# Three maximum products of a row tile issued back to back in one unit, in place of one product per unit

## The chip, the cores and the metric

The kernel runs on the 8 cores of one Trainium2 chip. Each core computes 4 of the 32 batches by itself; the weights are repeated on every core and the cores exchange nothing. The time of a run is that of its slowest core, in microseconds. A profile shows one execution on its slowest core, here core 2.

## What is computed

Two layers, each of them a gated cross-attention followed by a gated feed-forward part. x is 32 x 100 x 128, the context 32 x 1444 x 96; 16 heads of 8 channels.

```python
x = x + tanh(g_xattn[0]) * attention0(layernorm(x), ctx)   # 16 heads, softmax over 1444 keys
x = x + tanh(g_ffn[0])   * experts0(layernorm(x))          # 16 gated experts, causal attention inside a batch
x = x + tanh(g_xattn[1]) * attention1(layernorm(x), ctx)
x = x + tanh(g_ffn[1])   * experts1(layernorm(x))          # 8 experts, top 2, and a shared one
```

The softmax is the exact one: from the scores of each (head, query) row a value near the row's maximum over the 1444 keys is subtracted before the exponential. The kernel finds these maxima with a separate set of matrix products, and the change is about the place of those.

## The kernel before

**Passes, steps, units.** A pass is the attention of one batch in one layer; there are 8. The program is software-pipelined over steps -2 to 8. Step j runs the main part of pass j, prepares the keys and queries of pass j+2, finds the maxima of pass j+1 (and, late in the step, the first of pass j+2), and finishes pass j-1. A step has 48 units (12 tiles of keys by 4 groups of 4 heads). After step 8 a separate part, `mixture_of_experts`, does experts1; it is not touched.

**Main part of a unit.** TensorE computes the scores (line 1034, two matmuls of 200 columns in bf16), into one of 3 PSUM buffers; ScalarE takes the exponential (line 629); TensorE multiplies the result with the values (line 1048, 16 small matmuls a unit), in runs of four units, in every fourth unit.

**The maximum products.** The 1600 (head, query) rows of a pass are 13 tiles of 128 rows (12.5, padded). The 1444 keys are cut into thirds of 484, 480 and 480. For each tile there are three products in fp32r, all with the same stationary operand, the tile's 128 columns of `Qm` (line 954): DIFF (the third `k_r` part holds key third 2 minus key third 1), PLAIN (third 0) and BASE (third 1). ScalarE turns DIFF into `over` = max(DIFF, 0) (line 609). VectorE reduces PLAIN to a maximum (line 714) and takes the maximum of BASE + `over` (line 718), which covers the other two thirds. After the 39th product VectorE joins the two columns of maxima (`mmax`, line 722), TensorE transposes them (T, line 958), VectorE splits them into three bf16 parts (lines 732 to 736), and SyncE takes them by two DMAs into the rows of `Qp` that subtract them from the next pass's scores.

**Slots.** Everything on TensorE other than scores and values goes through one ring of 4 PSUM banks, the slots: a user (a letter and a number) takes the slot of the user 4 places ahead of it in the list, and TensorE waits in `fill` until that one has been read (`slot_read`). M are the products of pass j+1 (27 a step, tiles 4 to 12), N those of pass j+2 (12 a step, tiles 0 to 3), K the key projection, V the values, X and Q the queries, T the transposed maxima, O, A, W the end of the pass before, and the letters with F or R are the pieces of the two feed-forward parts that fit here.

**What sets the order.** No scheduler: each user has a unit, TensorE, ScalarE and VectorE all walk through the units in order and handle a unit's users in the same sequence, and each engine runs its queue in order. The maximum products get their units in `_slot_users` (line 107), the others from the table `OTHERS` (line 97). VectorE also works off chains of small operations (norms, gating, query parts), two of them at the end of each unit. The kernel before gives each product a unit of its own, from unit 0 to 33 for M and from 39 to 47 for N, with a doubling here and there.

```python
NSLOT = 4
M_START, M_END, T_AT, N_START = 0, 33, 38, 39
LAG = 3
RUN = 4
```

SyncE's queue (`pack`, line 437) copies the queries and the keys of the next pass from DRAM into `Qp` and `Kp` at the start of each step: 12 DMAs of 12.5 KB and then 6 of 361 KB.

Of the kernel before, what the change touches and what calls it, by code (L numbers as in the profile page):

```python
# [45 lines left out]
UNITS = KT * QUADS  # L46
CUT = [0, 484, 964, NK]
NTH = len(CUT) - 1
# [11 lines left out]
EARLY = 12  # L60
# [31 lines left out]
M_START, M_END, T_AT, N_START = 0, 33, 38, 39  # L92
# [13 lines left out]

def _slot_users():
    late = MAXES - EARLY
    users = [(M_START + n * (M_END - M_START) // (late - 1), "M", EARLY + n) for n in range(late)]
    users += [(N_START + n * (UNITS - N_START) // EARLY, "N", n) for n in range(EARLY)]  # L110
    return [(kind, i, at) for at, kind, i in sorted([*users, *OTHERS], key=lambda u: u[0])]


# [10 lines left out]
WEIGHED_AT = [[u for u in range(UNITS) if _weighed_at(u) == s] for s in range(2 * UNITS)]  # L124

USERS = _slot_users()
STEPS = range(-2, PASSES + 1)

# [1272 lines left out]
```

## Time and profile before

| | us |
|---|---|
| median of 3 runs | 557.79 (557.75 to 570.83) |
| profiled execution, its own time | 559.62 |
| span of its slowest core (2) | 557.8 |
| spans of the 8 cores | 547.1 to 557.8 |
| steps 0 to 7 on core 2 | 44.3, 48.8, 62.4, 61.0, 55.4, 57.1, 42.3, 28.4 |
| before step 0 | 65.5 |
| after the last scores | 92.6 |

The steps' limits are the starts of their first scores. How to read the profile: a page gives the busy time of the engines and groups of instructions; the queries behind it give the instructions in order of time, what each idle stretch ended with ("<-" names the releaser; "issue" means that the engine waited for nothing that the profile shows), and sums for chosen stretches. PEclk or "granted clock" is the share of TensorE's full 2.4 GHz that the chip granted; a single moment has either 1.0 (2.4 GHz) or 0.5 (1.2 GHz).

### The profile page before, as it was taken

To read this page: it belongs to the slowest core of one execution; us is meant where nothing else is said; L and a number is where in the kernel's file an instruction comes from. 1 tells how busy PE (TensorE), PEld (TensorE's weight loads), DVE (VectorE), ACT (ScalarE), POOL (GpSimd) and SP (SyncE) were. 2 spreads that over 40 slices of the span, in tenths; PEclk is the share of its full clock that TensorE was granted. 3 is DMA by queue.
4 is the path that set the end of the run, shared out by engine and by line. 5 is a ranking of instruction groups with operands and counts; after the bars stand their busy time and mean duration, and the time that the engine had idled before them with its cause. 6 is when DMAs were issued, how large, how long until landed. Compare 5 with 4: busy or idle time off the path is not lost. (4 is left out here: it accounts for less than half of the span.)

```text
span 557.8 us, 13874 instructions; the slowest of 8 cores (547.1 to 557.8 us)
## 1 busy us (share of the span) xinstructions
PE 449.4 (81%) x5222; PEld 332.1 (60%) x5222; DVE 353.0 (63%) x980; ACT 304.1 (55%) x692; POOL 152.9 (27%) x127
## 2 busy tenths in 40 slices
PE   2594389898798779969798979868995885499996
PEld 0352256666576657747586758656663553387774
DVE  3899286886947576366838783847761315776663
ACT  0352276785566466447656765647773675354331
POOL 1718070261404222150406040602000002344410
PEclk9996697997899897998899989989997898569999
DMA  8739667266039302660059005900591950000000
GB/s 167 226 91 132 118 87 84 91 91 82 2 99 115 47 2 91 88 81 4 21 120 119 5 23 110 126 4 3 127 123 15 317 153 1 1 1 1 1 0 16
DMA packets 19753, 41.63 MB, mean 75 GB/s; under 512 B 11807, under 2 KB 12863, under 8 KB 18791
## 3 DMA queue, kind: packets, MB, share of 16 engines
q1 hardware_dynamic: 19687, 40.73, 41.3%
q8 instruction: 43, 0.70, 0.6%
q14 instruction: 23, 0.19, 0.2%
HBM read 30.82 MB, written 9.77 MB: 73 GB/s over the span
## 5 line engine op out<-in xcount | busy, mean ns | idle before, releaser
L629 ACT ACTIVATE probs<-scores 128x400 f32<-128x400 f32 (+1 forms) x384 | 177.5, 507 | 112.7 <-PE scores L1034 111.6
L954 PE MATMUL slot<-k_r,Qm 128*128 128x480 f32 (+1 forms) x312 | 144.5, 499 | 10.5 <-DVE k_r L698 4.7
L1034 PE MATMUL scores<-Qp,Kp 99*128 99x200 bf16 (+1 forms) x768 | 127.1, 265 | 11.7 <-DMA Qp<-mscr 8.6
L714 DVE TENSOR_REDUCE mx<-slot 128x1 f32<-128x484 f32 x104 | 68.4, 657 | 88.3 <-PE slot L954 87.9
L1048 PE MATMUL o_ps<-probs,V 128*9 128x100 f32 (+1 forms) x3072 | 91.6, 262 | 19.3 <-issue 19.3
L1034 PEld LDWEIGHTS scores<-Qp,Kp 99*128 99x128 bf16 (+1 forms) x768 | 62.3, 107 | 59.4 <-issue 33.5
L1048 PEld LDWEIGHTS o_ps<-probs,V 128*9 128x9 f32 (+1 forms) x3072 | 65.6, 94 | 39.5 <-issue 28.9
L954 PEld LDWEIGHTS slot<-k_r,Qm 128*128 128x128 f32 x312 | 63.3, 210 | 23.3 <-DVE mx L718 9.4
L609 ACT ACTIVATE over<-slot 128x480 f32<-128x480 f32 x104 | 60.1, 578 | 21.4 <-PE slot L954 21.2
L718 DVE CUSTOM_DVE_ANT_0 over<-slot,over 128x480 f32<-128x480 f32 x104 | 67.7, 651 | 3.3 <-PE slot L954 2.9
L504 POOL TENSOR_TENSOR key_space<-key_space 128x480 f32<-128x480 f32 (+1 forms) x24 | 26.6, 1110 | 125.1 <-DVE key_space L702 125.1
L517 POOL TENSOR_TENSOR Qm<-q,columns 128x1600 fp32r<-128x1600 f32 x8 | 23.0, 2872 | 129.0 <-DVE q L745 129.0
L943 PE MATMUL slot<-ctx,wkv 96*128 96x480 f32 (+1 forms) x48 | 26.2, 634 | 11.1 <-PEq L394 11.1
L948 PE MATMUL slot<-wkv,ctx 96*128 96x128 f32 (+1 forms) x192 | 32.9, 298 | 2.4 <-DVE mx L714 2.4
L1196 ACT ACTIVATE silu<-clip 128x400 f32<-128x400 f32 x33 | 17.7, 536 | 29.1 <-DVE clip L1245 28.9
L948 PEld LDWEIGHTS slot<-wkv,ctx 96*128 96x128 f32 (+1 forms) x192 | 30.5, 207 | 5.0 <-DVE mx L714 3.0
L571 ACT ACTIVATE V<-slot 128x256 f32<-128x256 f32 (+1 forms) x48 | 18.8, 392 | 21.1 <-PE slot L948 21.0
L509 POOL TENSOR_TENSOR key_space<-key_space 128x480 bf16<-128x480 f32 (+1 forms) x24 | 28.7, 1196 | 1.9
L1161 PE MATMUL y_ps<-hT,key_space 128*128 128x400 f32 x64 | 27.2, 511 | 0.0
L506 POOL TENSOR_TENSOR key_space<-key_space 128x480 bf16<-128x480 f32 (+1 forms) x24 | 27.1, 1129 | 0.0
L1258 DVE TENSOR_TENSOR hT<-silu,up_ps 128x400 f32<-128x400 f32 x29 | 16.5, 569 | 11.0 <-PE up_ps L1079 8.2
L549 POOL TENSOR_TENSOR xT_lo<-xg,xT_hi 128x100 fp32r<-128x100 f32 x4 | 1.6, 400 | 78.8 <-ACT xT_hi L637 78.8
(217 smaller groups left out, 642.6 us busy)
## 6 DMA issues: line engine op xcount, KB each, us to landing
Kp<-kscr SPq DMA_DIRECT2D x48, 361.0 KB
kscr<-key_space SPq DMA_DIRECT2D x8, 1083.0 KB, 5.4
expert_space<-in_f_wgu SPq DMA_DIRECT2D x1, 4096.0 KB, 16.9
ctx<-in_ctxT SPq DMA_DIRECT2D x4, 541.5 KB, 15.3
expert_space<-in_f_w SPq DMA_DIRECT2D x1, 2048.0 KB, 19.8
Qp<-qscr SPq DMA_DIRECT2D x96, 12.5 KB
qscr<-qs SPq DMA_DIRECT2D x8, 75.0 KB, 2.8
rows<-in_rows SPq DMA_DIRECT2D x1, 266.0 KB, 9.3
```

The costliest lines, as they stand in the source:

```text
L504: nc.gpsimd.tensor_tensor(kr[:, third], k32[:, third], ks[:, 0, third], ALU.subtract).then_inc(k_res, 1)
L506: nc.gpsimd.tensor_tensor(ks[:, 1, third], k32[:, third], ks[:, 0, third], ALU.subtract).then_inc(k_res, 1)
L509: nc.gpsimd.tensor_tensor(ks[:, 2, third], kr[:, third], ks[:, 1, third], ALU.subtract).then_inc(k_split, 1)
L609: done = nc.scalar.activation(over[:, (MT * j + tile) % 2, :], src[:, 0:NPAIR], ACT.Relu)
L629: nc.scalar.activation(probs[0:w, n % NP_], scores[0:w, n % NE, 0:QW], ACT.Exp).then_inc(exped, 1)
L714: now_read(nc.vector.tensor_reduce(mx[:, 0, i:i + 1], src[:, 0:CUT[1]], AX.X, ALU.max), step, kind, n)
L718: now_read(nc.vector.tensor_tensor_reduce(more, src[:, 0:NPAIR], more, 1.0, -3.0e38, ALU.add, ALU.max, mx[:, 1, i:i + 1]), step, kind, n)
L948: last = nc.tensor.matmul(slot[0:KW[t], c:c + D], ctx_sb[:, j % B, KS[t]:KS[t] + KW[t]], wv_sb[:, j // B, :], start=True, stop=True)
L954: last = nc.tensor.matmul(slot[:, 0:CUT[part + 1] - CUT[part]], rounded(Qm[:, j % 2, cols(i // NTH, P)]), rounded(k_r[:, j % 2, CUT[part]: ...
L1034: last = nc.tensor.matmul(scores[0:KW[n], unit % NE, cols(a, 2 * NQ)], Kp[0:ROWS + SH, nb, g, KS[n]:KS[n] + KW[n]], Qp[0:ROWS + SH, nb, co ...
L1048: last = nc.tensor.matmul(o_ps[32 * a:32 * a + HD + 1, cols(q, NQ)], V[0:KW[n], j % 2, n, 4 * q + a, :], probs[0:KW[n], unit % NP_, cols(a ...
L1161: nc.tensor.matmul(y_ps[:, 0:TOK], sdn if e == E else wdn[:, e, c, :], hT[:, k % NB, :], start=(k == 0), stop=(k == NC - 1)).then_inc(down ...
```

## The change

Only `_slot_users` changes. A row tile is placed as a whole: its three products get the same unit. The 9 tiles of M stand in units 0, 4, 8, 12, 16, 20, 24, 28 and 33, the 4 of N in units 39, 41, 43 and 45. Number, operands and sequence of the products stay. Since a slot is given by the place in the list of users, the ring's neighbours change too.

```diff
 def _slot_users():
     late = MAXES - EARLY
-    users = [(M_START + n * (M_END - M_START) // (late - 1), "M", EARLY + n) for n in range(late)]
-    users += [(N_START + n * (UNITS - N_START) // EARLY, "N", n) for n in range(EARLY)]
+    tiles, first = late // NTH, EARLY // NTH
+    users = [(M_START + tile * (M_END - M_START) // (tiles - 1), "M", EARLY + NTH * tile + n) for tile in range(tiles) for n in range(NTH)]
+    users += [(N_START + tile * (UNITS - N_START) // first, "N", NTH * tile + n) for tile in range(first) for n in range(NTH)]
     return [(kind, i, at) for at, kind, i in sorted([*users, *OTHERS], key=lambda u: u[0])]
```

**Place 1: TensorE in units 8 to 11 of step 3.** 954 (955 in the new file) are the maximum products, 1034 the scores, 1048 the values, 943 the keys, 974 the output projection W, 1009 the transposed expert inputs FM. Before:

```order
L1034 MATMUL scores<-Qp,Kp 128x200 x2
L954 MATMUL slot<-k_r,Qm 128x484
L1004 MATMUL slot<-v,prT 100x64
L1034 MATMUL scores<-Qp,Kp 128x200 x4
L954 MATMUL slot<-k_r,Qm 128x480
L943 MATMUL slot<-ctx,wkv 128x480
L1034 MATMUL scores<-Qp,Kp 128x200 x2
L954 MATMUL slot<-k_r,Qm 128x480
L974 MATMUL slot<-wqo,headsT 100x128
L1009 MATMUL slot<-ident,expert_space 128x100 x4
L1048 MATMUL o_ps<-probs,V 9x100 x16
```

Now:

```order
L1035 MATMUL scores<-Qp,Kp 128x200 x2
L955 MATMUL slot<-k_r,Qm 128x480
L955 MATMUL slot<-k_r,Qm 128x484
L955 MATMUL slot<-k_r,Qm 128x480
L1005 MATMUL slot<-v,prT 100x64
L1035 MATMUL scores<-Qp,Kp 128x200 x4
L944 MATMUL slot<-ctx,wkv 128x480
L1035 MATMUL scores<-Qp,Kp 128x200 x2
L975 MATMUL slot<-wqo,headsT 100x128
L1010 MATMUL slot<-ident,expert_space 128x100 x4
L1049 MATMUL o_ps<-probs,V 9x100 x16
```

Three products stand together in unit 8, and the units 9 to 11 have none. VectorE at the same place, first before, then now (880/881 multiplies out the expert pairs, 701/702 and 698 round the keys, 769/771 add the attention to x):

```order
L714 TENSOR_REDUCE mx<-slot 128x1
L880 TENSOR_TENSOR expert_space<-slot,rwd 100x1024
L701 CAST k_r<-key_space 128x480
L702 CAST key_space<-key_space 128x480
L718 ISA over,mx<-slot,over 128x480
L718 ISA mx 128x1
L769 TENSOR_TENSOR gated<-slot,rows 100x128
L771 SCALAR_TENSOR_TENSOR x_sb<-gated,tg,x_sb 100x128
L698 TENSOR_TENSOR k_r<-key_space 128x480
L702 CAST key_space<-key_space 128x480
L714 TENSOR_REDUCE mx<-slot 128x1
```

```order
L715 TENSOR_REDUCE mx<-slot 128x1
L719 ISA over,mx<-slot,over 128x480
L719 ISA mx 128x1
L881 TENSOR_TENSOR expert_space<-slot,rwd 100x1024
L702 CAST k_r<-key_space 128x480
L703 CAST key_space<-key_space 128x480
L770 TENSOR_TENSOR gated<-slot,rows 100x128
L772 SCALAR_TENSOR_TENSOR x_sb<-gated,tg,x_sb 100x128
L699 TENSOR_TENSOR k_r<-key_space 128x480
L703 CAST key_space<-key_space 128x480
L715 TENSOR_REDUCE mx<-slot 128x1
```

The second reading of a tile moved from behind the multiplication of the pairs and two roundings to the front of them.

**Place 2: TensorE in units 28 to 30 of step 3**, where the queries of pass j+2 are made: 961 (X) transposes, ScalarE copies the result, 964 (Q) multiplies it. Before, then now:

```order
L1034 MATMUL scores<-Qp,Kp 128x200 x2
L961 MATMUL slot<-ident,xq 128x100
L1034 MATMUL scores<-Qp,Kp 128x200 x2
L954 MATMUL slot<-k_r,Qm 128x480
L1034 MATMUL scores<-Qp,Kp 128x200 x2
L954 MATMUL slot<-k_r,Qm 128x480
L964 MATMUL slot<-xqT,wqo 128x100
```

```order
L1035 MATMUL scores<-Qp,Kp 128x200 x2
L955 MATMUL slot<-k_r,Qm 128x480
L955 MATMUL slot<-k_r,Qm 128x484
L955 MATMUL slot<-k_r,Qm 128x480
L962 MATMUL slot<-ident,xq 128x100
L1035 MATMUL scores<-Qp,Kp 128x200 x4
L965 MATMUL slot<-xqT,wqo 128x100
```

Between X and Q there were two units' scores and two maximum products; the two products are gone from between them.

**Place 3: TensorE in units 38 to 42 of step 3**, from T (958) on; 984 are the transposed expert inputs FT. Before, then now:

```order
L958 MATMUL slot<-ident,mmax 13x128
L1034 MATMUL scores<-Qp,Kp 128x200 x2
L954 MATMUL slot<-k_r,Qm 128x480
L954 MATMUL slot<-k_r,Qm 128x484
L1048 MATMUL o_ps<-probs,V 9x100 x16
L1034 MATMUL scores<-Qp,Kp 82x200 x2
L954 MATMUL slot<-k_r,Qm 128x480
L984 MATMUL slot<-ident,expert_space 128x100 x4
L1034 MATMUL scores<-Qp,Kp 82x200 x2
L954 MATMUL slot<-k_r,Qm 128x480
L1034 MATMUL scores<-Qp,Kp 82x200 x2
L954 MATMUL slot<-k_r,Qm 128x484
```

```order
L959 MATMUL slot<-ident,mmax 13x128
L1035 MATMUL scores<-Qp,Kp 128x200 x2
L955 MATMUL slot<-k_r,Qm 128x480
L955 MATMUL slot<-k_r,Qm 128x484
L955 MATMUL slot<-k_r,Qm 128x480
L1049 MATMUL o_ps<-probs,V 9x100 x16
L1035 MATMUL scores<-Qp,Kp 82x200 x2
L985 MATMUL slot<-ident,expert_space 128x100 x4
L1035 MATMUL scores<-Qp,Kp 82x200 x2
L955 MATMUL slot<-k_r,Qm 128x480
L955 MATMUL slot<-k_r,Qm 128x484
L955 MATMUL slot<-k_r,Qm 128x480
```

The second tile's BASE product, the last row here, stands in unit 41; it stood in unit 42.

## Rows read from the trace of the kernel before

**Rows 1.** Sums by stretch, core 2; the first row names the columns.

```profile
core 2: us, PE busy (x) PEld busy (x) DVE busy (x) ACT busy (x) POOL busy (x), PEclk, DMA share, GB/s
0.00:65.50 65.50, 31.94 (x97) 18.10 (x98) 45.45 (x109) 16.89 (x34) 27.63 (x30) 0.88 0.75 144
...
221.00:282.00 61.00, 51.44 (x677) 39.70 (x672) 39.56 (x120) 35.31 (x84) 17.06 (x14) 0.94 0.38 61
...
436.80:465.20 28.40, 23.44 (x470) 16.14 (x466) 7.56 (x35) 20.46 (x52) 0.40 (x1) 0.94 0.59 183
```

**Rows 2.** Who TensorE waited for: us in total, times, longest us.

```profile
PE slot L958 <- DVE mmax L722: 20.0, 7, 5.9
PE o_ps L1048 <- issue: 19.3, 5, 7.6
...
PE scores L1034 <- DMA Qp<-mscr: 8.6, 1, 8.6
...
PE slot L1014 <- DVE mx L714: 3.1, 4, 0.8
PE slot L1009 <- DVE mx L718: 3.0, 4, 0.7
...
PE slot L971 <- DVE mx L718: 2.0, 4, 0.5
...
PE slot L964 <- ACT xqT L577: 1.0, 1, 1.0
```

**Rows 3.** TensorE in order of time, step 0: start, us, instruction, [idle before].

```profile
107.52 0.68 PE L954 MATMUL slot<-k_r,Qm 128*128 128x480 f32 x2
108.04 0.34 PE L1034 MATMUL scores<-Qp,Kp 99*82 99x200 bf16 x2
108.16 0.46 PE L954 MATMUL slot<-k_r,Qm 128*128 128x484 f32 x1
108.46 0.34 PE L1034 MATMUL scores<-Qp,Kp 99*82 99x200 bf16 x2
...
112.23 0.52 PE L1034 MATMUL scores<-Qp,Kp 99*128 99x200 bf16 x4
112.53 0.47 PE L954 MATMUL slot<-k_r,Qm 128*128 128x484 f32 x1
```

**Rows 4.** SyncE in order of time, at the start of step 3.

```profile
220.07 8.33 SPq L448 DMA_DIRECT2D Qp<-qscr  x12
```

**Rows 5.** Sums by stretch in step 3; columns as in the first group.

```profile
240.00:244.00 4.00, 3.25 (x51) 2.47 (x51) 3.93 (x7) 2.61 (x7) 3.57 (x4) 1.00 0.99 116
...
248.00:252.00 4.00, 1.19 (x30) 0.95 (x29) 0.00 (x0) 0.00 (x0) 0.00 (x0) 0.94 0.00 0
252.00:256.00 4.00, 4.00 (x35) 3.35 (x38) 2.80 (x12) 2.64 (x7) 0.00 (x0) 0.64 0.02 4
```

**Rows 6.** DMA queues from 247 to 251 us: packets, MB, share.

```profile
q8 instruction: 1, 0.02, 2.5%
```

**Rows 7.** TensorE in order of time, step 3.

```profile
250.81 0.90 PE L1048 MATMUL o_ps<-probs,V 128*9 128x100 f32 x27 [3.85 <-issue]
...
271.60 0.27 PE L958 MATMUL slot<-ident,mmax 128*13 128x128 f32 x1 [2.82 <-DVE mmax L722]
...
276.07 0.69 PE L954 MATMUL slot<-k_r,Qm 128*128 128x484 f32 x2
```

**Rows 8.** VectorE in order of time, step 3.

```profile
266.42 2.79 DVE L788 SCALAR_TENSOR_TENSOR mask<-chosen,idle,mask 100x16 f32<-100x16 f32 x1
...
271.26 0.18 DVE L722 TENSOR_REDUCE mmax<-mx 128x13 f32<-128x26 f32 x1
...
275.58 0.64 DVE L718 CUSTOM_DVE_ANT_0 over<-slot,over 128x480 f32<-128x480 f32 x1
```

**Rows 9.** GpSimd in order of time, step 3.

```profile
266.32 2.86 POOL L517 TENSOR_TENSOR Qm<-q,columns 128x1600 fp32r<-128x1600 f32 x1 [19.29 <-DVE q L745]
```

**Rows 10.** Weight loads of the maximum products: ns min/median/max.

```profile
L954 PEld LDWEIGHTS slot<-k_r,Qm x312: 186/190/338, 22.9 to 415.9; 128*128 128x128 f32 x156
```

## The prediction

> **What bounds the kernel now.** I read the sums by stretch first, then who TensorE waited for, then three places in order of time. The steps are TensorE's: in step 3 it is busy 51.44 of 61.00 us, VectorE 39.56, ScalarE 35.31 [rows 1]. The last main step, with no maximum product, no keys and no expert work, takes 28.40 us. So the products matter, but only where TensorE's own pace sets the time, and two waits in every full step cut the steps into pieces.
>
> The first is the wait that the trace calls "issue", 19.3 us in five pieces [rows 2]. In step 3 TensorE stops among the value products and resumes at 250.81 after 3.85 us [rows 7]; from 248 to 252 VectorE, ScalarE and GpSimd do nothing at all [rows 5], so no engine is late. What is left is the one packet of the "instruction" queue that passes between 247 and 251 us [rows 6], just after the data DMAs, which filled the 16 DMA engines to 0.99 from 240 to 244 [rows 5]. I read it so: TensorE's next piece of program lies in the DMA engines behind the copies of the next pass's queries and keys. SyncE starts these at 220.07 [rows 4], so the wait ends 30.7 us later, whatever TensorE did in between. Afterwards the granted clock is 0.64 over 252 to 256 [rows 5]: part of it at 1.2 GHz.
>
> The second is T, which waits for the joined maxima: 20.0 us in seven pieces [rows 2], 2.82 us in step 3 [rows 7]. There VectorE is late: a tiny operation takes it 2.79 us from 266.42 [rows 8] while GpSimd spreads the queries over `Qm` from 266.32 for 2.86 us [rows 9]; the last readings and `mmax`, at 271.26 [rows 8], queue behind it.
>
> Ahead of step 0, 65.50 us, VectorE is busy 45.45 and TensorE 31.94 [rows 1], and the end is a DMA, 8.6 us [rows 2].
>
> **Part 1, the distance of products.** In the ring of step 0, a lone product is followed by scores 0.30 us after its start (108.16 to 108.46), and starts 0.12 after the scores ahead of it; two units of scores with no product between them hold the next product off 0.30 instead of 0.12 (112.23 to 112.53), so a unit of scores is 0.18 [rows 3]. The lone product costs 0.30 + 0.12 - 0.18 = 0.24 us. Two neighbours need 0.52 (107.52 to 108.04) where one needs 0.30, so the joined one costs 0.22; other reading errors of 0.01 to 0.02 allow 0.21 against 0.25. I take 0.03 us saved, with 0.00 and 0.04 as ends. A tile has two joined products: 0.06 us. There are 104 tiles, 6.2 us if all counted (0 to 8.3). My reason is the weight load ahead of each product, 190 ns [rows 10], which scores of 0.18 cover less well than a product of 0.22.
>
> The Trainium skill, "TensorE: Matmul & The Clock Gate", section "Back-to-back issue gap", gives an isolated matmul a spacing of N/2.4 + 2.5 ns, an estimate of 202 ns for 480 columns beside any neighbour. By that alone part 1 would be zero. The 0.24 and 0.22 us [rows 3] speak for a small difference, but they are near the reading error.
>
> Where does it count? 17 of the 104 tiles lie ahead of step 0 (4 N, then 9 M and 4 N), under a DMA's wait: nothing. In steps 0 to 5, 13 tiles each: those of units 0, 4, 8 and 12 lie ahead of the program wait, whose end the DMAs set: nothing. The one of unit 33 lies between Q and T, where VectorE is late: nothing. Eight remain (16, 20, 24, 28, and four N), 0.48 us a step; in step 6 all nine lie ahead of the wait. Steps 0 and 1 have short program waits or none on this core, so up to five more tiles each may count; I leave these in the range. Sum: 6 x 0.48 = 2.9 us gained (0 to 4.5).
>
> **Part 2, readings that move on VectorE.** Today FM waits for the reading of a BASE product (3.0 us, four times), FO for that of a PLAIN one (3.1 us, four times), A for another (2.0 us, four times) [rows 2]. By the new ring FM takes the slot of a product three units old, FO that of a DIFF product, which ScalarE reads, and A that of the keys, again ScalarE. So up to 8.1 us of waits go, 2.0 in each of steps 2 to 5. But all of them lie ahead of the program wait in the same step: what is late next is the program, and the wait named "issue" grows by the same 2.0 us. Step 4 shows no such wait now and has perhaps 1 us of room. I count 0; the other end is 8.1 us gained.
>
> **Part 3, X and Q.** Between them stood two units of scores and two products, 2 x 0.18 + 2 x 0.24 = 0.84 us; now 0.36. In this time X must end, ScalarE relieve `over` of its DIFF product and copy `xqT`. Where nothing at all stood between them TensorE waited 1.0 us [rows 2], so the new wait is between 0 and 1.0 - 0.36 = 0.6. I take 0.2 in each of six steps: 1.2 us lost (0 to 3.8). What depends on Q (queries, GpSimd, the late VectorE, T) starts no later for it, since the products that stood ahead of Q are gone from there too.
>
> **Part 4, after T.** The third product of unit 41 takes the slot of the third of unit 39. VectorE read that one in 275.58 + 0.64 = 276.22, 4.6 us after T's start at 271.60 [rows 7, 8], because the splitting of the maxima and of the queries stands ahead. TensorE came to the two products of unit 42 at 276.07 [rows 7], the second some 0.2 later; without one unit of scores it comes to the third product of unit 41 at about 276.1. So the wait is about 0.1 us: nothing. What covers it is TensorE's slow clock in these 4 us; without that cover the bill is rival C.
>
> **Part 5, the clock.** Longer program waits in four steps mean, now and then, a longer stretch at 1.2 GHz. From 252 to 256 a clock of 0.64 cost 0.36 x 4.00 = 1.4 us [rows 5]. I take one such piece: 1.4 us lost (0 to 5.6).
>
> **Sum.** -2.9 + 0 + 1.2 + 0 + 1.4 = -0.3 us on the profiled execution's 559.62: 559.3. The median of the runs shown lies 1.8 us lower (557.79); I forecast **557.0**, rounding towards the gain of steps 0 and 1. All of the work (number of products, their sizes, DMAs, exponentials, readings) is as before.
>
> **The rivals.**
> - **B, the gains arrive.** The program wait is not bound to the DMAs but to TensorE's place in the program; then parts 1 and 2 both count: 6.2 x 87/104 = 5.2 and 8.1, less 1.2: 12.1 us, 546 us. For it: the same waits of 0.7 us recur in four steps. Against: the wait's end sits just behind the DMA load, and the steps without it are the shorter ones. 10%.
> - **C, slower: the burst overtakes VectorE.** A tile's two readings are 0.64 us each [rows 8], in a row on one engine, while TensorE makes a tile's three products in 0.24 + 2 x 0.22 = 0.68. If TensorE reaches unit 41 at full clock, some 3.0 us after T (0.68 for the first burst, 5 units of scores at 0.18, a run of values, two more products), it waits 4.6 - 3.0 = 1.6 us, and a further 1.4 for the clock if that wait slows it: 3.0 us in six steps, 18 us: 575. It decides from the point where TensorE needs under 4.6 us from T to the third product of unit 41. Against: the clock is slow there precisely because T waited. 12%.
> - **D, colder clock.** Bursts and pauses in turn leave TensorE in slow stretches that it does not have now. One extra piece of 1.4 us in each of the seven steps with maximum products: 9.8 less the gain of part 1: 565. 13%. The Trainium skill, same page, section "A second HAM failure mode: psum-queue depth-cycling", speaks against this change: short idles between groups of products that take turns in PSUM banks can make the clock swing. The step 3 sums show 1.00 through such short waits at 240 to 244 [rows 5], so I do not give it more.
> - **E, nothing happens.** The joined product costs what the lone one does, the waits only change places: 558 to 560. 20%, inside my forecast's own range.
>
> My forecast, with part 1 real but mostly absorbed, has 45%, from 554 to 560.
>
> **The numbers.** A measurement here tells about 2% (11 us) from no change. Faster by that needs B with some help from the other ends (below 546.6): 0.06. Slower (above 568.9) is C and a little of D: 0.12. Within: 0.82. The range takes in most of B and all of D and leaves out the far end of C: 546 to 567.
>
> **What would show it.** Right: TensorE's waits for VectorE at FM, FO and A gone or under 0.3 us, the "issue" waits grown by 1 to 2 us each in steps 2, 3 and 5 and ending as long after SyncE's first `Qp` copy as before; T's waits still near 2.8; steps 2 to 5 each within 1.5 us of now; a wait at Q of 0 to 0.6. Joined products 0.21 to 0.22 us apart. Wrong: new waits at the products of units 41 and 43 (C), a granted clock lower by 0.02 or more over steps 0 to 6 (D), or "issue" waits unchanged in length while the steps are shorter by 2 us (B).

## The result and the profile after

The changed kernel took **563.93 us** (median of 4 runs, 563.48 to 564.81), the kernel before 557.77 in the same session. The ratio is 1.0136, 95% interval 1.0105 to 1.0166. So it is slower by 1.4%: less than the 2% that the prediction called a change, but clear of the measurement's uncertainty. The forecast was 557.0, a small gain.

Here and below the ratios leave disturbed executions out, which the medians do not, so a ratio is not quite the quotient of two medians. The slowest core of one execution moves by some us between executions, so I also use the mean of the eight cores' spans over the runs compared: 551.4 us before (16 runs, mean granted clock 0.9123), 558.2 after (4 runs, 0.8989). The 16 runs are those of session 1 of the experiments, as no core spans are on record for the kernel before in the result's own session; in the two later sessions the same mean is 551.8 and 552.0, so between sessions it moves by 0.6 us. If every us at a clock c is counted as having lost 1 - c, before lost 551.4 x 0.0877 = 48.4 us and after 558.2 x 0.1011 = 56.4. These 8.0 us are as much as the whole difference of 6.8 us and more, but they are a bound and not a price: clock lost while TensorE waits costs nothing, and part of it lies outside the changed steps (below).

Spans and granted clocks of the changed kernel's profiled execution (its own time was 563.48 us):

```profile
core 0: 561.7 us, clock 0.892
...
die 0 (median of its cores): 558.3 us, clock 0.896
die 1 (median of its cores): 559.8 us, clock 0.899
```

The same of the kernel before:

```profile
die 0 (median of its cores): 553.9 us, clock 0.910
die 1 (median of its cores): 551.2 us, clock 0.913
```

Sums by stretch of the changed kernel, core 0: ahead of step 0, steps 3 and 4, the last main step; columns as in [rows 1].

```profile
0.00:65.10 65.10, 32.21 (x97) 18.20 (x97) 46.77 (x109) 17.18 (x34) 27.66 (x30) 0.86 0.72 144
218.40:280.00 61.60, 51.81 (x680) 40.21 (x672) 41.90 (x119) 35.78 (x85) 17.05 (x14) 0.92 0.42 62
280.00:340.90 60.90, 52.42 (x676) 40.49 (x673) 41.76 (x119) 36.14 (x85) 17.05 (x14) 0.92 0.39 64
441.40:468.90 27.50, 23.26 (x470) 16.18 (x466) 7.56 (x35) 20.60 (x52) 0.40 (x1) 0.94 0.59 191
```

Step 4 of the kernel before, core 2:

```profile
282.00:337.40 55.40, 49.58 (x677) 38.36 (x674) 39.60 (x121) 35.39 (x84) 17.06 (x14) 0.97 0.41 66
```

The stretch ahead of step 0 and the last step are as in [rows 1]. Step 3 is 0.6 us longer, and step 4 stands out: 60.90 us where it was 55.40, the clock 0.92 where it was 0.97. These are two different cores; in the mean of the eight cores step 4 grew by 2.8 us (55.6 to 58.4) and step 3 by 0.9.

Who TensorE waited for in the changed kernel, answering [rows 2] (the lines are one further down):

```profile
PE o_ps L1049 <- issue: 24.4, 6, 7.8
PE slot L959 <- DVE mmax L723: 20.9, 7, 6.2
...
PE slot L955 <- DVE mx L715: 5.3, 4, 2.5
...
PE slot L978 <- DVE fxn L269: 3.6, 3, 1.7
...
PE slot L1010 <- DVE expert_space L881: 2.3, 4, 0.6
PE slot L965 <- ACT xqT L578: 2.0, 5, 1.0
PE slot L962 <- DVE xq L269: 1.0, 4, 0.3
...
PE slot L1015 <- ACT expert_space L603: 0.9, 4, 0.2
```

The waits for VectorE's readings ahead of FM, FO and A (8.1 us) are gone or small: 2.3 and 0.9 us remain, for other releasers. Against that the program waits grew from 19.3 us in five pieces to 24.4 in six, T's by 0.9, and those of Q (2.0) and X (1.0) are there. One more wait is new, and the prediction does not name it: FX (line 978), the transposed input of the feed-forward part in unit 19, waits 3.6 us for VectorE in three pieces. Before it was

```profile
PE slot L977 <- DVE fxn L268: 0.6, 1, 0.6
```

In the mean of the cores, steps 0 to 7, it is 4.2 us where it was 0.8. This takes back more than half of what the waits ahead of FM, FO and A gave up.

SyncE's first `Qp` copy and the program wait behind it, in steps 3 and 4 of the changed kernel (core 0, in order of time; SyncE's rows first):

```profile
217.74 8.33 SPq L449 DMA_DIRECT2D Qp<-qscr  x12
...
279.38 8.84 SPq L449 DMA_DIRECT2D Qp<-qscr  x12
```

```profile
247.07 1.34 PE L1049 MATMUL o_ps<-probs,V 128*9 128x100 f32 x25 [4.59 <-issue]
...
311.10 1.00 PE L1049 MATMUL o_ps<-probs,V 128*9 128x100 f32 x17 [2.33 <-issue]
```

The first ends 29.3 us after its copies began, the second 31.7; before it was 30.7 [rows 4, 7]. TensorE came earlier (24.7 us after the copies in step 3, 26.9 before), and had to wait for the same end: 4.59 us in place of 3.85. In step 4 it now comes early enough to meet a wait that it had missed. Sums of the changed kernel around that one:

```profile
307.00:311.00 4.00, 0.82 (x17) 0.42 (x16) 1.79 (x11) 1.17 (x4) 0.00 (x0) 0.90 0.07 8
311.00:315.00 4.00, 3.90 (x29) 2.91 (x30) 1.52 (x5) 1.58 (x3) 0.00 (x0) 0.50 0.01 4
```

After the wait TensorE runs at 1.2 GHz for the whole of the next 4 us. In the mean of the eight cores the time at 1.2 GHz in steps 0 to 7 rose from 56.3 to 69.1 us, which is 6.4 us of lost clock; outside these steps it rose by 5 us more, where the change touches little. By thirds of steps 0 to 5 (16 units each) it went from 7.9 to 12.9 us, from 19.6 to 20.9 and, around and behind T, from 14.7 to 22.5.

### The profile page after: what moved, and what is told of

Read it like the earlier page. It is cut to its first block and busy times, and to the rows that moved or that the text cites. A ratio compares the mean times of both kernels' runs of the same rounds, so it can differ in the third digit from the quotient of the medians.

```text
span 561.7 us, 13875 instructions; the slowest of 8 cores (555.6 to 561.7 us)
## 1 busy us (share of the span) xinstructions
PE 450.0 (80%) x5222; PEld 334.8 (60%) x5222; DVE 365.4 (65%) x980; ACT 305.3 (54%) x692; POOL 152.7 (27%) x127
## 5 line engine op out<-in xcount | busy, mean ns | idle before, releaser
L1035 PE MATMUL scores<-Qp,Kp 99*128 99x200 bf16 (+1 forms) x768 | 116.6, 265 | 10.0 <-DMA Qp<-mscr 7.0
L955 PE MATMUL slot<-k_r,Qm 128*128 128x480 f32 (+1 forms) x312 | 109.5, 462 | 10.8 <-DVE mx L715 5.3
L1049 PE MATMUL o_ps<-probs,V 128*9 128x100 f32 (+1 forms) x3072 | 93.3, 264 | 24.4 <-issue 24.4
L1035 PEld LDWEIGHTS scores<-Qp,Kp 99*128 99x128 bf16 (+1 forms) x768 | 64.0, 107 | 53.9 <-issue 33.2
L955 PEld LDWEIGHTS slot<-k_r,Qm 128*128 128x128 f32 x312 | 58.6, 214 | 25.8 <-DVE mx L715 8.5
L944 PE MATMUL slot<-ctx,wkv 96*128 96x480 f32 (+1 forms) x48 | 27.5, 662 | 11.4 <-PEq L395 11.2
L949 PEld LDWEIGHTS slot<-wkv,ctx 96*128 96x128 f32 (+1 forms) x192 | 28.7, 210 | 1.6 <-DVE mx L719 0.7
L507 POOL TENSOR_TENSOR key_space<-key_space 128x480 bf16<-128x480 f32 (+1 forms) x24 | 26.9, 1120 | 0.0
## 6 DMA issues: line engine op xcount, KB each, us to landing
expert_space<-in_f_w SPq DMA_DIRECT2D x1, 2048.0 KB, 20.9
```

Source lines behind the costliest of these rows:

```text
L944: last = nc.tensor.matmul(slot[:, 0:CUT[i + 1] - CUT[i]], wk_sb[:, j // B, :], ctx_sb[:, j % B, CUT[i]:CUT[i + 1]], start=True, stop=True)
L949: last = nc.tensor.matmul(slot[0:KW[t], c:c + D], ctx_sb[:, j % B, KS[t]:KS[t] + KW[t]], wv_sb[:, j // B, :], start=True, stop=True)
L955: last = nc.tensor.matmul(slot[:, 0:CUT[part + 1] - CUT[part]], rounded(Qm[:, j % 2, cols(i // NTH, P)]), rounded(k_r[:, j % 2, CUT[part]: ...
L1035: last = nc.tensor.matmul(scores[0:KW[n], unit % NE, cols(a, 2 * NQ)], Kp[0:ROWS + SH, nb, g, KS[n]:KS[n] + KW[n]], Qp[0:ROWS + SH, nb, co ...
L1049: last = nc.tensor.matmul(o_ps[32 * a:32 * a + HD + 1, cols(q, NQ)], V[0:KW[n], j % 2, n, 4 * q + a, :], probs[0:KW[n], unit % NP_, cols(a ...
```

## The experiments

There are twelve kernels in three sessions. The ratio is to the kernel before of the same session; "mean core" is the mean of the eight cores' spans over the runs compared (with its standard error, where given), and it is finer than the ratio.

**Session 1: which half of the change, and does the program wait matter?** Two kernels make half of the change each. m_only keeps the old line for N:

```
-    users = [(M_START + n * (M_END - M_START) // (late - 1), "M", EARLY + n) for n in range(late)]
+    tiles, first = late // NTH, EARLY // NTH
+    users = [(M_START + tile * (M_END - M_START) // (tiles - 1), "M", EARLY + NTH * tile + n) for tile in range(tiles) for n in range(NTH)]
```

n_only keeps the old line for M:

```
+    tiles, first = late // NTH, EARLY // NTH
     ...
-    users += [(N_START + n * (UNITS - N_START) // EARLY, "N", n) for n in range(EARLY)]
+    users += [(N_START + tile * (UNITS - N_START) // first, "N", NTH * tile + n) for tile in range(first) for n in range(NTH)]
```

before_paced and after_paced hold back the six big `Kp` copies of a step, so that one starts every six units in place of all at once (`scored` counts TensorE's units of scores):

```
                     for t, part in enumerate(TERMS):
                         r = 2 * t * HD
+                        if j >= 1:
+                            sp.wait_ge(scored, UNITS * (j - 1) + 6 * t + 1)
                         sp.dma_start(Kp[r:r + 2 * HD, nb, :, :],
```

> Edit: only the nine tiles of M (units 0 to 33) are issued in threes; the four of N stay spread as before. Theory 1 (what was lost is lost around the program wait of units 15 to 17: TensorE arrives earlier, the DMAs set the end, the longer idle is followed by a longer stretch at 1.2 GHz): all of the loss is here, 562 to 565 us, with the program waits of steps 3 and 5 starting 2 us earlier, as in the changed kernel. Theory 2 (the bursts after T, in units 39 to 45, where VectorE is behind with the splitting, make TensorE wait and cool): nearly no loss, 557 to 559.

Measured: 561.71 us, ratio 1.0055 (1.0017 to 1.0092); mean core 553.9 (0.5), clock 0.9032.

> Edit: only the four tiles of N (units 39 to 45) are issued in threes; the nine of M stay spread. Theory 1: 556 to 559 us, no loss. Theory 2: 562 to 565 us, with waits of 1 us and more at the products of units 41 and 43.

Measured: 560.12 us, ratio 1.0044 (1.0016 to 1.0073); mean core 554.3 (0.3), clock 0.9124.

Neither theory holds alone: each half costs somewhat under half of the whole, in different ways. M grouping loses 553.9 x 0.0968 = 53.6 us to the clock, 5.2 more than before, and is 2.5 longer. If each of these 5.2 us of clock cost its full length, M grouping without them would gain 2.7; no run shows that. N grouping loses 48.6 to the clock, as before, and is 2.9 longer; the waits of 1 us and more at units 41 and 43 that theory 2 expected are not there (at most 0.35 us, below). The halves add up to 5.4 of the 6.8 us; with errors of some 0.5 us on each, the rest may be noise or the two together.

> Edit: the kernel before, but SyncE issues the six copies of the keys (361 KB each) one after the other, each after a wait for units 1, 7, 13, 19, 25 and 31 of the running step, in place of all at once. Theory 1 says that TensorE's next piece of program waits behind these copies in the DMA engines: then the 'issue' waits (some 20 us over the steps) shrink to under 6 us and the time falls by 12 to 20 us, to 538 to 546. If the wait has nothing to do with the copies: 556 to 560, with the waits as they are.

Measured: 531.56 us, ratio 0.9518 (0.9475 to 0.9561); mean core 526.1 (0.5), clock 0.9296. The gain is larger than theory 1 expected (538 to 546).

> Edit: the changed kernel (all tiles in threes) with the same pacing of the key copies. Theory 1: with the program wait gone, what TensorE gains ahead of it arrives, so this one is as fast as the paced kernel before or up to 6 us faster (534 to 546), and the loss of 6 us has turned. Theory 2 (bursts cost on their own): still 4 to 7 us slower than the paced kernel before.

Measured: 537.04 us, ratio 0.9614 (0.9570 to 0.9659); mean core 529.7 (0.4), clock 0.9196.

Pacing took the program waits of steps 0 to 7 from 20.1 to 0.9 us (mean of cores) and the time at 1.2 GHz from 56.3 to 37.0. This shows that these waits hang on the `Kp` copies, and that much of the cold clock is their consequence. Yet without them the change costs 3.6 us still, 5.5 by the medians, where theory 2 expected 4 to 7. So about half of the loss does not come from the program wait.

**Session 2: which tiles?** All four stand on the paced base. paced_m and paced_n carry the edits above. paced_head and paced_tail cut the M tiles in two:

```
-    users = [(M_START + n * (M_END - M_START) // (late - 1), "M", EARLY + n) for n in range(late)]
+    tiles, first = late // NTH, EARLY // NTH
+    spread = [(M_START + n * (M_END - M_START) // (late - 1), "M", EARLY + n) for n in range(late)]
+    joined = [(M_START + tile * (M_END - M_START) // (tiles - 1), "M", EARLY + NTH * tile + n) for tile in range(tiles) for n in range(NTH)]
+    users = joined[:21] + spread[21:]
```

This is paced_head: the seven tiles of units 0 to 24 are joined. paced_tail ends in `spread[:21] + joined[21:]`: the tiles of units 28 and 33 are joined.

> The base is the kernel before with the six key copies of a step spread over the step, which ran in 531.56 us and has 0.9 us of program waits in place of 20.1; here its M tiles alone are grouped. Theory 1, M grouping costs by a colder clock that comes from the chain X, Q, T: T waits of about 15 to 16 us (14.1 in the base), granted clock lower by 0.01 and +3 to +5 us: 535 to 537 us. Theory 2, the costs of grouping lie in N tiles once the program wait is gone: within 1 us of the base.

Measured: 533.21 us, ratio 0.9550 (0.9519 to 0.9581); mean core 526.1 (0.3), clock 0.9221.

> The paced base with the N tiles alone grouped. If N grouping costs time of its own (2.9 us in the mean of cores without pacing, at an unchanged clock), it costs here 2 to 3 us too: 533.5 to 534.5 us. If that cost came only by way of the program wait, which pacing removes: 531 to 532 us.

Measured: 534.69 us, ratio 0.9585 (0.9556 to 0.9615); mean core 528.9 (0.5), clock 0.9286.

> The paced base with the first seven M tiles (units 0 to 24) grouped, and the last two spread as before. Theory 1 (the two tiles beside X, Q and T do the damage): T waits 14 us, clock as in the base, and the joined products save 0.03 us each: 529 to 532 us. Theory 3 (bursts anywhere leave a colder clock): half or more of the loss of the kernel with all M tiles grouped, 533 to 535 us.

Measured: 529.56 us, ratio 0.9489 (0.9454 to 0.9525); mean core 523.2 (0.5), clock 0.9266.

> The complement: in the paced base only the last two M tiles (units 28 and 33) are grouped. Theory 1: the whole loss of M grouping is here, T waits of 15 to 16 us, clock lower by 0.01, 534 to 537 us. Theory 3: near the base, 531 to 533 us.

Measured: 536.28 us, ratio 0.9589 (0.9554 to 0.9625); mean core 528.9 (0.2), clock 0.9274. T's waits of steps 0 to 6 come to 16.1 us (14.1 in the base), about as expected, but the clock is lower by 0.002 and not by 0.01.

Against the 526.1 us of the base: seven tiles joined bring 2.9 us, the last two cost 2.8, N's tiles cost 2.8. The sum, 2.7, answers to the 3.6 of after_paced within the errors (each difference is uncertain by 0.6 to 0.8); M's two parts give -0.1 where paced_m measured 0.1. The base ran in session 1 alone, where the kernel before took 551.4 us in the mean against 551.8 in session 2, so 0.5 us of each difference may be the session. Theory 3, bursts cost wherever they stand, has fallen. Theory 1 holds in that the loss of M sits in the last two tiles; that M as a whole would cost 3 to 5 us here was a miss. The ratios alone (0.9489 against 0.9518) would not tell a gain of the first seven tiles from nothing.

**Why the last two tiles cost.** The chain from Q to T, in step 3 of before_paced, core 1, TensorE and then VectorE:

```profile
249.77 0.40 PE L966 MATMUL slot<-xqT,wqo 128*128 128x100 f32 x2
...
256.85 0.37 PE L960 MATMUL slot<-ident,mmax 128*13 128x128 f32 x1 [2.83 <-DVE mmax L724]
```

```profile
248.86 0.66 DVE L716 TENSOR_REDUCE mx<-slot 128x1 f32<-128x484 f32 x1
...
250.22 0.66 DVE L720 CUSTOM_DVE_ANT_0 over<-slot,over 128x480 f32<-128x480 f32 x1
...
251.18 0.32 DVE L747 TENSOR_SCALAR q<-slot,columns 128x100 f32<-128x100 f32 x1
...
256.52 0.18 DVE L724 TENSOR_REDUCE mmax<-mx 128x13 f32<-128x26 f32 x1
```

The same of paced_tail, core 1:

```profile
251.38 0.44 PE L969 MATMUL slot<-xqT,wqo 128*128 128x100 f32 x2
...
258.85 0.27 PE L963 MATMUL slot<-ident,mmax 128*13 128x128 f32 x1 [3.14 <-DVE mmax L727]
```

```profile
251.12 0.66 DVE L719 TENSOR_REDUCE mx<-slot 128x1 f32<-128x484 f32 x1
251.69 0.65 DVE L723 CUSTOM_DVE_ANT_0 over<-slot,over 128x480 f32<-128x480 f32 x1
...
253.06 0.32 DVE L750 TENSOR_SCALAR q<-slot,columns 128x100 f32<-128x100 f32 x1
...
258.52 0.18 DVE L727 TENSOR_REDUCE mmax<-mx 128x13 f32<-128x26 f32 x1
```

In the base the tile's readings lie apart, at 248.86 and 250.22, and VectorE writes `q` 1.41 us after Q's start on TensorE (249.77 to 251.18). With the tile joined both readings stand in a row behind the tile's last product, the router's chain waits behind them, and `q` comes 1.68 us after Q (251.38 to 253.06). From `q` to `mmax` it is 5.34 us against 5.46. So T comes 7.47 us after Q in place of 7.08, and its wait is 3.14 in place of 2.83. The same two pairs, 1.41 and 7.08 against 1.68 and 7.48, are the medians over steps 1 to 4 of all eight cores without the pacing too, for the kernel before and for the changed kernel. VectorE's queue holds the chain, not TensorE's pace.

What else can follow from 0.3 to 0.4 us more of wait is seen in step 5, where T's wait is the shorter one. The two T rows, before_paced first, then paced_tail, core 1 of each:

```profile
366.64 0.27 PE L960 MATMUL slot<-ident,mmax 128*13 128x128 f32 x1 [1.43 <-DVE mmax L724]
```

```profile
368.35 0.27 PE L963 MATMUL slot<-ident,mmax 128*13 128x128 f32 x1 [1.81 <-DVE mmax L727]
```

And the sums over the 5 us behind each, in the same order:

```profile
366.64:371.64 5.00, 5.00 (x86) 3.61 (x87) 4.42 (x17) 4.64 (x13) 0.00 (x0) 1.00 0.15 36
```

```profile
368.35:373.35 5.00, 5.00 (x50) 3.50 (x50) 3.33 (x14) 3.48 (x10) 0.00 (x0) 0.66 0.19 43
```

At 1.00 TensorE's record has 86 matmuls in 5 us, at 0.66 only 50. On all eight cores of the traces of seven kernels T's wait in step 5 was 1.44 us or less (before, before_paced, n_only, head_only, paced_n, paced_head, paced_n40: 56 cores), and a stretch at 1.2 GHz followed on two; in five it was 1.81 (after, after_paced, m_only, paced_m, paced_tail: 40 cores), and one followed on 27. The length alone does not decide, as in step 1 of the kernel before waits of 2.38 us on core 3 and 2.08 on core 7 were followed by 6 us at 2.4 GHz. The changed kernel's step 5: a wait of 1.81 us ends at 391.13, and behind it the clock is 0.65.

```profile
391.10:396.00 4.90, 4.87 (x50) 3.79 (x51) 3.75 (x14) 3.46 (x10) 0.00 (x0) 0.65 0.14 36
```

Counted by the starts of the scores (median of cores, steps 0 to 5), paced_tail gains 1.1 us up to unit 38, where T stands, and from there to the next step it is longer by 0.1, 0.5, 0.8, -0.5, 0.3 and 1.5 us, 2.7 together: the longer wait in each step, and the cold stretch of step 5. In this one execution 1.6 us of loss remain; over the runs it is 2.8. The time at 1.2 GHz in steps 0 to 7 as a whole is not longer for it (35.4 us against 37.0), as other cold stretches fell away; step 3 is 0.5 shorter for that reason.

**Why N's tiles cost.** TensorE from T to the next step, step 2 of before_paced and then of paced_n, core 1 of each. Both have 3.4 us at 1.2 GHz, from 0.5 us ahead of T.

```profile
201.49 0.37 PE L960 MATMUL slot<-ident,mmax 128*13 128x128 f32 x1 [2.84 <-DVE mmax L724]
...
201.89 1.15 PE L956 MATMUL slot<-k_r,Qm 128*128 128x480 f32 x2
202.97 1.52 PE L1050 MATMUL o_ps<-probs,V 128*9 128x100 f32 x32
204.42 0.37 PE L1036 MATMUL scores<-Qp,Kp 99*82 99x200 bf16 x2
...
211.70 0.34 PE L1036 MATMUL scores<-Qp,Kp 99*128 99x200 bf16 x2
```

```profile
204.25 0.37 PE L961 MATMUL slot<-ident,mmax 128*13 128x128 f32 x1 [2.84 <-DVE mmax L725]
...
204.66 1.55 PE L957 MATMUL slot<-k_r,Qm 128*128 128x480 f32 x3
206.14 1.34 PE L1051 MATMUL o_ps<-probs,V 128*9 128x100 f32 x32
207.41 0.37 PE L1037 MATMUL scores<-Qp,Kp 99*82 99x200 bf16 x2
...
208.08 1.35 PE L957 MATMUL slot<-k_r,Qm 128*128 128x480 f32 x3
...
209.55 0.90 PE L957 MATMUL slot<-k_r,Qm 128*128 128x480 f32 x3
...
214.99 0.35 PE L1037 MATMUL scores<-Qp,Kp 99*128 99x200 bf16 x2
```

VectorE of paced_n at the tile of unit 41:

```profile
208.25 0.63 DVE L721 CUSTOM_DVE_ANT_0 over<-slot,over 128x480 f32<-128x480 f32 x1
```

From T to the next step it is 10.21 us against 10.74. The value products behind the first tile end 2.93 us after T against 3.16, since one product more (0.4 us at 1.2 GHz) falls into the cold stretch, of which the warm end gives part back: 0.23. And the tile of unit 41 takes 1.35 us where the next takes 0.90: its third product waits 0.3 to 0.4 us for the reading that ends at 208.88. The two together are the 0.5 us of this step. This core shows the wait at its longest: over steps 1 to 4 of the eight cores it is 0.1 to 0.35 us where TensorE is at 2.4 GHz by then and nothing where it is still at 1.2, and in steps 0 and 5 there is none. It adds up to about 0.5 us a core, so it is the smaller part of N's 2.8 us. Counted as above, paced_n is longer behind unit 38 by 0.1, 0.5, 0.8, -0.5, 1.3 and 0.1 us, 2.3 together. (Ahead of unit 38 it is 2.5 us shorter in that one execution, all in steps 0 and 1, where the M tiles are as before. I have no cause for that; the mean over the runs keeps 2.8 us of loss.) That N's tiles cost is shown by the runs; how the cost divides is read from one step and not tested.

**Session 3: absorption, and two attempts at a repair.** head_only is paced_head without the pacing.

> The kernel before, unpaced, with only the first seven M tiles (units 0 to 24) grouped. With the key copies spread this edit brought 2.9 us in the mean of cores (0.9489 against 0.9518). Theory 1, absorption: unpaced, what these tiles save ahead of the program wait is given back to it, 'issue' waits longer by 1 to 2 us in steps 2, 3 and 5, ratio 0.998 to 1.002, 557 to 559 us. Rival, the wait moves with TensorE: ratio 0.993 to 0.996, 554 to 556 us.

Measured: 559.63 us, ratio 1.0020 (0.9987 to 1.0053); mean core 552.3 (0.4), 552.0 (0.3) before in the same session; clock 0.9040, before 0.9113.

The 2.9 us that the same edit brings on the paced base are gone. Its program waits add up to 23.3 us (20.1 before, mean of cores), time at 1.2 GHz 64.7 us (56.3). So the absorption is shown. It comes with more time at 1.2 GHz: 552.3 x 0.0960 = 53.0 us of clock lost against 49.0 before, half of the changed kernel's 8.0, and this with T's waits nearly as they were (2.86 and 1.43 us in the traces, 2.83 and 1.43 before). So a good part of the changed kernel's colder clock comes with the first seven tiles, and the last two are not its only source. Since head_only costs 0.4 us and m_only 2.5, the first seven tiles gain nothing without the pacing and the last two cost about 2.

paced_n40 and after_paced_t39 change one number of the table each:

```
-M_START, M_END, T_AT, N_START = 0, 33, 38, 39
+M_START, M_END, T_AT, N_START = 0, 33, 38, 40     # paced_n40
+M_START, M_END, T_AT, N_START = 0, 33, 39, 39     # after_paced_t39, paced_head_t39
```

> The paced kernel with its N tiles grouped (534.69 us), the tiles one unit later each: units 40, 42, 44, 46 in place of 39, 41, 43, 45. Theory 1, N costs because a whole tile runs at 1.2 GHz right after T and the third product of the second tile waits 0.3 us for VectorE's reading: the first tile comes later and both costs shrink, 0.4 to 0.7 us less a step, 531.5 to 533 us. Theory 2, three products in a row cost the same wherever they stand after T: 534 to 535 us.

Measured: 535.16 us, ratio 0.9598 (0.9565 to 0.9631); mean core 529.2 (0.3). No better than paced_n: theory 2. Moving N's tiles a unit later brings nothing: the first tile is still partly in the cold stretch (its products start 2.3, 2.9 and 3.3 us after T in steps 2 and 4, while the clock is at 1.2 GHz until 2.9 or later), and other waits appear, some 0.3 us ahead of FT. What exactly of N's 2.8 us could be repaired stays open.

> The changed kernel with the key copies spread (537.04 us), T one unit later and behind the first N tile, so that three products (0.7 us) and a unit of scores fill part of its wait. Theory 1, the length of the T wait sets the clock after it: waits of 3.15 and 1.81 us become 2.2 to 2.5 and 0.9 to 1.2 us, step 5 keeps 2.4 GHz after T on nearly all cores, 531 to 534 us. Theory 2, bursts of products set the clock: T waits shorter, stretches at 1.2 GHz as many as before, 536 to 538 us.

Measured: 537.72 us, ratio 0.9638 (0.9604 to 0.9673); mean core 528.6 (0.8). Theory 1 is half right. Step 5 kept 2.4 GHz behind T on all eight cores (two of eight before the edit), and T's wait fell to 0.4 us and less; but the time gained is 1.1 us in the mean, uncertain by 0.9, and none on the slowest core. The clock rose from 0.9196 to 0.9250, 3 us of lost clock less, and step 5 itself is no shorter (50.5 us against 50.3). So that the cold stretch behind T costs its length in time is not confirmed by this run. Where the wait went, step 3, core 3 (the last number in brackets is the idle time before the row):

```profile
257.17 0.49 PE L957 MATMUL slot<-k_r,Qm 128*128 128x480 f32 x1 [0.88 <-DVE mx L717]
258.04 0.27 PE L961 MATMUL slot<-ident,mmax 128*13 128x128 f32 x1 [0.39 <-DVE mmax L725]
261.30 1.57 PE L957 MATMUL slot<-k_r,Qm 128*128 128x480 f32 x3 [1.36 <-DVE mx L717]
```

T's wait of 3.15 us is now spread over the N products ahead of it and behind it (0.88 + 0.39 + 1.36 us), all for VectorE. Filling TensorE's gap brings VectorE no nearer, and VectorE's queue sets when these slots come free.

> The best so far (first seven M tiles grouped, key copies spread, 529.56 us), with T one unit later. Here one N product (0.25 us) and a unit of scores come ahead of T: T wait 2.85 becomes 2.4 to 2.6 us, the clock after it as before: 528 to 530 us. If the wait's end moves with T (VectorE's queue is reordered with it), 530 to 532 us.

Measured: 530.17 us, ratio 0.9491 (0.9445 to 0.9536); mean core 522.0 (1.2). The time is as without the move (529.56, 523.2), within the expected 528 to 530 but for 0.2 us. T's wait fell further than expected, to 1.64 us in steps 1 to 4 where 2.4 to 2.6 was forecast, and a stretch at 1.2 GHz still followed on 24 of these 32.

**A version that beats both.** Spreading the `Kp` copies alone brings 4.8% (531.56 us). With the first seven M tiles joined it is 529.56 us, ratio 0.9489; that its last 2 us are real rests on the mean of the cores (526.1 to 523.2, uncertain by 0.8 and by the session).

## Why the prediction was wrong

- **The forecast itself** (no change to a small gain, 557.0) failed in its sign. The steps that failed are part 3's "T starts no later", part 1's count of N's tiles and of the tile of unit 28 as gains together with part 4's "nothing", and part 5's single piece of clock. The nearest rival is D, the colder clock, 565 at 13%: the time is 1 us off, and the clock of steps 0 to 6 fell by 0.018, just short of its sign of 0.02. That the time comes so close is in part luck. D wanted the whole loss out of bursts and pauses taking turns; N's half costs 2.9 us at an unchanged clock, and on the paced base the bursts of the first seven tiles cost 1.4 us of clock at most (523.2 x 0.0734 = 38.4 against 526.1 x 0.0704 = 37.0) and bring more than that. Without the pacing the same tiles cost 4.0 us of clock, with program waits that are 3.2 us longer; whether those waits are all of it no run separates.
- **Part 1, the product distance: right in sign and nearly in size.** A lone product between scores holds the next scores off by 247 ns, the three of a joined tile by 229 each (starts of the products in the trace of the changed kernel and of before). That is 0.05 us a tile, predicted 0.06. Where a product stood beside key work it cost only 219 ns before; such tiles save nothing. The gain showed only once the program wait was gone: 2.9 us for the seven tiles. An estimate from the distance, 49 tiles of steps 0 to 6 at 0.054 us, is at most 2.6, so it can be nearly all of that. But part 1 also counted the four N tiles and the tile of unit 28 of each step as gains: N's tiles cost 2.8 us, the last two M tiles 2.8.
- **Part 2, the readings that move: right at FM, FO and A, incomplete beyond them.** Those waits fell from 8.1 to some 3 us. But the ring gave new waits for VectorE in their place, at FX above all (0.8 to 4.2 us, mean of cores), of which the prediction says nothing. On the paced base, where no program wait can take the gain, all of TensorE's waits in steps 0 to 7 come to 39.7 us without and 39.5 with the first seven tiles joined: the moved readings brought nothing in sum.
- **Part 3, X and Q: this step failed.** The direct term was about right (0.15 us at Q a step, predicted 0.2, and a wait of 0.27 at X that was not predicted). But I wrote that "what depends on Q (queries, GpSimd, the late VectorE, T) starts no later for it". I had looked at TensorE's queue alone. On VectorE the tile's two readings came as a pair in front of the chain that writes `q`: 1.68 us in place of 1.41, T's wait 3.15 in place of 2.82, and 1.81 in place of 1.43 in step 5. With the tile of unit 33 this is what the last two tiles cost, 2.8 us on the paced base and about 2 without the pacing.
- **Part 4, after T: mis-sized.** I had 0.1 us of wait at the third product of unit 41 and counted nothing. It is 0.1 to 0.35 in steps 1 to 4, about 0.5 us over the steps, and with one product more in the cold stretch, and what else is not separated, N's tiles cost 2.8 us. The wait is rival C's mechanism at a small part of its price: on the core shown TensorE reaches that product 4.3 us after T, not 3.0 as C needed, VectorE ends its reading at 4.6.
- **Part 5, the clock: the term that was furthest off.** I took one piece of 1.4 us; by spans and clocks 8.0 are lost, of which 6.4 lie in steps 0 to 7 by the traces. I counted longer program waits alone, and those too low: with the first seven tiles by themselves the clock loses 4.0 us (a new wait came in step 4, with 6.8 us at 1.2 GHz behind it on the core shown, where 3.4 had been). And I did not ask what a longer wait of T does. On core 2 of the trace of before, waits of 2.82 us ended in a cold stretch and waits of 1.43 did not; nothing stood between, and part 3's own upper end was 0.6 us more. What of the 8.0 us turned into time is not shown: after_paced_t39 got 3 us of clock back and 1.1 of time.

The Trainium skill, "TensorE: Matmul & The Clock Gate", section "A second HAM failure mode: psum-queue depth-cycling", has the clock swing where TensorE idles shortly and often between groups of products. By that rule paced_head, with its bursts, should be the colder and the slower kernel. Its clock is a little lower (0.9266 against 0.9296, each uncertain by 0.0012), but it is 2.9 us faster in the mean: on the paced base the rule's loss does not show. From the same page, section "Back-to-back issue gap", the 202 ns for 480 columns are the spacing of an isolated matmul; the prediction took them for any neighbour, though the same section has weight load and matmul together set the spacing in a stream. Measured are 247 ns for a lone product among scores and 229 for joined ones. The measurement decides, and it is for grouping.

## What to carry to other kernels

When work is grouped on one engine, follow the readers of the group too: two readings in a row on VectorE are a block of 1.3 us, and what counts is which short chain stands behind it. Read in the trace which idle times stand ahead of stretches at 2.4 and at 1.2 GHz, and where a wait would grow from the one kind towards the other, give the forecast a branch with a cold stretch in it. And look first for a wait whose end is set elsewhere (here the program, behind the bulk copies): as long as it stands, gains ahead of it come to nothing, and taking it away was worth 25 us in the mean of the cores (551.4 to 526.1), where the order of the products was worth 3.

## What the hardware showed unexpectedly

- TensorE can stand without a late engine behind bulk copies: 20.1 us of such waits fell to 0.9, and the time at 1.2 GHz by 19 us, when six copies were started six units apart, with not a byte fewer. That it is the program that waits is read from the one packet of the "instruction" queue at the wait's end [rows 6].
- In step 5 an idle time of 1.44 us or less ahead of T was followed by 2.4 GHz on 54 of 56 cores, one of 1.81 us by a stretch at 1.2 GHz on 27 of 40; in other steps waits of 2.08 and 2.38 us were followed by 2.4 GHz.
- The operation behind `mmax` on VectorE in step 3, `qr` of 128x100 elements, took 0.42 us in before_paced and 0.84 in paced_tail, with GpSimd at work on `expert_space` beside it in both. What makes the difference was not tried.
